# Constant key rows, stores that land past a stage border, and a PE order with 86 maxima ahead

## What was changed

The wait for the last stores of phase A is moved from the end of phase A to the start of phase B, on the queues of SyncE and GpSimd alone. The filling of the constant rows of the two key buffers leaves VectorE: the first buffer's is done by GpSimd at the start of phase A, the second's by GpSimd at the start of phase B, and PE waits for the second only at the first M of group 1. MAX_AHEAD goes from 120 to 86, and TENSOR_ORDER is another string with the same count of each letter. Two small tiles and the semaphores of the stores are allocated outside the phases.

```diff
--- before.py
+++ after.py
@@ -340,9 +340,7 @@
         group_done, acc_out = sem("group_done"), sem("acc_out")
         pair_done = sem("pair_done")
         bias_in, bias_done, gate_done = sem("bias_in"), sem("bias_done"), sem("gate_done")
-        pair_stored = [sem(f"pair_stored{s}") for s in range(QS)]
-        v_stored = [sem(f"v_stored{s}") for s in range(VS)]
-        g_stored = [sem(f"g_stored{s}") for s in range(ZS)]
+        pair_stored, v_stored, g_stored = c["pair_stored"], c["v_stored"], c["g_stored"]
         block = stack.enter_context(nc.Block())
         maxima_before = [sum(MAXIMA_IN[kind] for kind, _ in A_GROUPS[FIRST_MAXIMA_FROM:g]) for g in range(GROUPS + 1)]
 
@@ -449,13 +447,6 @@
             over_blocks(sp, body)
             sp.wait_ge(first_in, 16 * (3 * NQB + 4))
 
-            for s in range(QS):
-                sp.wait_ge(pair_stored[s], 16 * (NBLK * QK // QS + 1))
-            for s in range(VS):
-                sp.wait_ge(v_stored[s], 16 * (NBLK * TT // VS + 1))
-            for s in range(ZS):
-                sp.wait_ge(g_stored[s], 16 * (NBLK * 2 * TT // ZS + 1))
-
         @block.gpsimd
         def _(pool):
             future = c["future"]
@@ -463,6 +454,9 @@
             pool.wait_ge(future_done, 1)
             pool.affine_select(out=future[:, TB - P:TB], in_=future[:, TB - P:TB], compare_op=ALU.is_ge, fill=MASK,
                                base=0, pattern=[[-1, P]], channel_multiplier=1).then_inc(future_done, 1)
+            pool.wait_ge(future_done, 2)
+            nc.gpsimd.memset(c["ks_first"][3 * DH:P, :], M_UNIT).then_inc(future_done, 1)
+            pool.wait_ge(future_done, 3)
             pool.wait_ge(bias_in, 16)
 
             def body(i, u, last):
@@ -828,13 +822,13 @@
     return UNITS.index((qb, kt // 2 % 2 * 2, TT * qb // 2))
 
 
-MAX_AHEAD = 120
+MAX_AHEAD = 86
 VALUES_BEHIND, SUMS_BEHIND = 0, 0
 TENSOR_ORDER = """
-SMSSMSMMSSMSMMSVSSSUSMSSVSSMSMSSMMSVSMMSMSUSMMSSMVSMUUMSMSSMMVMSSVSMMSSMMSVSMMSMSMSMVSSMMSMSUSMM
-SSMSMSMSSUMSSMMSVSMMSSMMSUMSMSMMSMSVMSMSMVSSMMSVSUSMMSUUMMSSSMMVMSMSMSMSVSMSSVSMSMMSSVSMMSSMMSVM
-SSMSVSMSSVSSMMSMSSVSMSUSSMSMVMSSMSMVMSSUMSMSSUSMSMSMSUMSSMSMVSMUSMSMSMSVMMUSMSSMMVSMMMVSMMSSMSMV
-MMSMSSMVMSMSSMVMSMSMMSMSSMSMMVMMSMSMMVMSMMVMMSVSMMSMVMSSMSMVMSSMMVSMMVMSMSVMMSMSVMUMVMMUUUUUMM
+SMSMMMMSSMMSMSMSMSMVSSSMUSMSSVSMSSMSMSMSMSUMSSMSMVSMSVMSMUUMMSSMSMVMSSMMSMSVSSMMMSSVSMSSMMSVMSSS
+MVSMSMMSSSMSUSMSSMMSUSMMSSMSMVSMSMSMSMSUMSSMSMUMSSMMMSVSMMSUMSMVUSMMMSSMMVMSMMSMSVSMSSVMSSMMSVSS
+MSMVSSMSVSSSVMSSMMSSSVSMSUMSSVSSMSVMSMMSSUSMMSSUSSMMMSUSMSMSMVSUSMSMSVMUMSSMMSMVMMSSMMSMVMSMSSMS
+MMVMMSSMSMVMMSMVSSSMMVMSMMMVSMSMMVMSMMVSMMMSSMSMSMSMVMSSSMMVSMMVMMMVSSMMSVMSSMSSMMUMMVVMMUUUUU
 """
 
 
@@ -925,8 +919,7 @@
         psum = sb("psum", [P, 2, G, TB], F32)
         total = sb("total", [P, 2, G, TB], F32)
         mpart, future = c["mpart"], c["future"]
-        mpair = sb("mpair", [P, 2, G * TT], F16)
-        mrows = sb("mrows", [P, 2, DH], F16)
+        mpair, mrows = c["mpair"], c["mrows"]
         craw = sb("craw", [P, 2, TB], F32)
         sraw = sb("sraw", [P, 2, TB], F32)
         sums_in = sb("sums_in", [P, 2, G * TB // P], F32)
@@ -979,6 +972,15 @@
                         out.append((item[0], "first_scale", tiles // 4 - 1))
             return out
 
+        def phase_a_stores_landed(eng):
+
+            for s in range(QS):
+                eng.wait_ge(c["pair_stored"][s], 16 * (NBLK * QK // QS + 1))
+            for s in range(VS):
+                eng.wait_ge(c["v_stored"][s], 16 * (NBLK * TT // VS + 1))
+            for s in range(ZS):
+                eng.wait_ge(c["g_stored"][s], 16 * (NBLK * 2 * TT // ZS + 1))
+
         @block.sync
         def _(sp):
             def load(g, piece):
@@ -998,6 +1000,7 @@
                                      ).then_inc(group_in[u], 16)
 
             sp.sem_inc(group_in[0], LOADS * 16)
+            phase_a_stores_landed(sp)
             for g in range(1, B):
                 for piece in range(1 + NQB):
                     load(g, piece)
@@ -1046,6 +1049,11 @@
 
         @block.gpsimd
         def _(pool):
+            phase_a_stores_landed(pool)
+            for u in range(1, B):
+                nc.gpsimd.memset(ks[u][KD:P, :], M_UNIT).then_inc(init_done, 1)
+            pool.wait_ge(init_done, B - 1)
+
             def body(items):
                 for g, kind, *s in items:
                     if kind == "tile":
@@ -1129,9 +1137,6 @@
 
         @block.vector
         def _(dve):
-            for u in range(B):
-                nc.vector.memset(ks[u][KD:P, :], M_UNIT).then_inc(init_done, 1)
-            dve.wait_ge(init_done, B)
             lasts = [j for j in range(FIRST_MAXIMA) if MAXIMA[j][0] != MAXIMA[j + 1][0]]
             ends = lasts + [FIRST_MAXIMA - 1]
 
@@ -1215,7 +1220,6 @@
 
         @block.tensor
         def _(pe):
-            pe.wait_ge(init_done, B)
             pe.sem_inc(max_scored, FIRST_MAXIMA)
 
             def body(items):
@@ -1229,6 +1233,8 @@
                             wait(pe, max_taken, FIRST_MAXIMA)
                         if j == 0:
                             wait(pe, group_in[u], LOADS * 16 * (g // B + 1))
+                            if 0 < g < B:
+                                wait(pe, init_done, g)
                         width = P * (t + 1) if cb == qb else TB
                         n = g * N_M + j
                         wait(pe, max_taken, n + 1 - M_BANKS)
@@ -1437,6 +1443,11 @@
         c["vs_first"] = sb("vs0", [P, T // P, DH], F32)
         c["mpart"] = sb("mpart", [P, part_of(NQB, 0, 0)], F32)
         c["future"] = sb("future", [P, TB], F32)
+        c["mpair"] = sb("mpair", [P, 2, G * TT], F16)
+        c["mrows"] = sb("mrows", [P, 2, DH], F16)
+        c["pair_stored"] = [sem(f"pair_stored{s}") for s in range(QS)]
+        c["v_stored"] = [sem(f"v_stored{s}") for s in range(VS)]
+        c["g_stored"] = [sem(f"g_stored{s}") for s in range(ZS)]
         with ExitStack() as early:
             esb = lambda name, shape, dt: early.enter_context(nc.sbuf_tensor(name, shape, dt))
             c["w_qkv"] = esb("w_qkv", [P, 2, KC, NQKV], F16)
```

## The computation

```python
xn = _layernorm(x, axis=-1)                       # x: (2, 2048, 1024)
q = (xn @ Wq.T).reshape(b, t, 32, 32).transpose(0, 2, 1, 3)
k = (xn @ Wk.T).reshape(b, t, 8, 32).transpose(0, 2, 1, 3)
v = (xn @ Wv.T).reshape(b, t, 8, 32).transpose(0, 2, 1, 3)
q = q * cos + _rotate_half(q) * sin
k = k * cos + _rotate_half(k) * sin
qg = q.reshape(b, 8, 4, t, 32)
scores = jnp.einsum('bhgtd,bhkd->bhgtk', qg, k) / math.sqrt(32)
scores = jnp.where(causal, scores, finfo.min)
attn = jax.nn.softmax(scores, axis=-1)
ctx = jnp.einsum('bhgtk,bhkd->bhgtd', attn, v)
s = ctx.transpose(...).reshape(b, t, E) @ Wo.T
g = _silu((xn @ (qw * sw).T) + bias)
return x + s * g
```

## Baseline

| what | value |
|---|---|
| median of 3 runs | 2988.78 us (2987.21 to 2988.93) |
| the profiled execution | 2987.03 us |
| its span | 2985.3 us |
| PE busy | 2838.2 us (95%) |
| DVE (VectorE) busy | 2285.7 us (77%) |
| ACT (ScalarE) busy | 1719.7 us (58%) |
| POOL (GpSimd) busy | 1318.7 us (44%) |
| L1236 MATMUL p_max (M) | 814.0 us busy in 9976 instructions |
| L1249 MATMUL p_sc (S) | 820.6 us busy in 10240 instructions |
| L1158 TENSOR_REDUCE mpart<-p_max | 926.6 us, mean 680 ns |
| L1114 ACTIVATE prob<-p_sc | 1387.3 us in 2560 instructions |

### Its profile

One profiled execution on the slowest core, in us unless ns is written; L12 is line 12 of the kernel. 1 busy time (PEld: TensorE's weight loads), 2 busy tenths in 40 slices (PEclk: granted clock), 3 DMA queues, 4 the chain that ended last, 5 costly groups with the idle time before them and its releaser, 6 DMA issues. The chain is left out here.

```text
span 2985.3 us, 83679 instructions
## 1 busy us (share of the span) xinstructions
PE 2838.2 (95%) x34202; PEld 1333.5 (45%) x34202; DVE 2285.7 (77%) x5415; ACT 1719.7 (58%) x3084; POOL 1318.7 (44%) x1207
## 2 busy tenths in 40 slices
PE   4699999999979999999999999999999999879999
PEld 3355555555433444444444444444444443334444
DVE  8677776777579888888988888898898888424453
ACT  3332322322215798888889879888987987911110
POOL 1011111111103686686677668668766866810000
PEclk7799999999997999999999999999999999999999
DMA  6231222312312534543443453444345334467774
GB/s 253 82 103 58 92 88 88 102 59 85 83 62 85 116 79 90 113 87 80 100 99 83 91 123 81 90 100 95 72 100 118 78 90 90 113 199 257 247 250 151
DMA packets 187397, 330.59 MB, mean 111 GB/s; under 512 B 71936, under 2 KB 116992, under 8 KB 174464
## 3 DMA queue, kind: packets, MB, share of 16 engines
q1 hardware_dynamic: 159360, 174.11, 19.3%
q0 software_dynamic: 13824, 100.67, 16.9%
q10 hardware_dynamic: 13824, 50.34, 4.9%
HBM read 143.13 MB, written 80.22 MB: 75 GB/s over the span
## 5 line engine op out<-in xcount | busy, mean ns | idle before, releaser
L1114 ACT ACTIVATE prob<-p_sc,exp_scale 128x512 f32<-128x512 f32 (+3 forms) x2560 | 1387.3, 635 | 217.8 <-PE p_sc L1249 205.9
L1158 DVE TENSOR_REDUCE mpart<-p_max 128x1 f32<-128x512 f32 x1502 | 926.6, 680 | 104.6 <-PE p_max L1236 100.0
L1236 PE MATMUL p_max<-ks,qs 96*32 96x512 f16 (+3 forms) x9976 | 814.0, 354 | 29.4 <-DVEq L1143 14.4
L1249 PE MATMUL p_sc<-qs,ks 98*32 98x512 f16 (+3 forms) x10240 | 820.6, 349 | 7.9 <-ACT prob L1114 6.0
L1264 PE MATMUL p_val<-prob,vs 128*32 128x512 f32 (+3 forms) x5120 | 585.6, 530 | 7.6 <-POOL prob L1060 6.4
L1081 POOL TENSOR_TENSOR total<-prob 128x512 f32<-128x512 f32 x384 | 482.0, 1288 | 126.3 <-ACT prob L1114 124.8
L1161 DVE CUSTOM_DVE_ANT_0 p_max<-p_max,future 128x128 f32<-128x128 f32 x992 | 464.2, 515 | 84.6 <-PE p_max L1236 77.1
L1081 POOL TENSOR_TENSOR psum<-prob 128x512 f32<-128x512 f32 x384 | 491.0, 1381 | 22.5 <-DMA total<-psum 16.8
L1236 PEld LDWEIGHTS p_max<-ks,qs 96*32 96x32 f16 x9976 | 274.9, 96 | 432.9 <-DVE mpart L1158 175.2
L1249 PEld LDWEIGHTS p_sc<-qs,ks 98*32 98x32 f16 x10240 | 282.5, 95 | 415.0 <-ACT prob L1114 263.1
L747 PE MATMUL acc<-xt,w_qkv 128*128 128x512 f16 x1920 | 434.8, 380 | 1.2 <-ACT xt L659 1.2
(11 more groups left out here) (108 smaller groups left out, 2105.0 us busy)
## 6 DMA issues: line engine op xcount, KB each, us to landing
total<-psum POOLq DMA_DIRECT2D x96, 1024.0 KB, 7.9
qs<-q_pairs SPq DMA_DIRECT2D x192, 128.0 KB, 4.0
xin<-in_x SPq DMA_DIRECT2D x32, 512.0 KB, 4.1
q_pairs<-pair SPq DMA_DIRECT2D x64, 256.0 KB, 3.0
gate<-gout SPq DMA_DIRECT2D x64, 256.0 KB, 2.1
contexts<-craw SPq DMA_DIRECT2D x64, 256.0 KB, 2.0
gin<-gate ACTq DMA_DIRECT2D x32, 512.0 KB, 6.5
x_again<-in_x ACTq DMA_DIRECT2D x32, 512.0 KB, 9.5
```

Source lines behind the costliest of these rows:

```text
L1114: nc.scalar.activation(prob[:, step % P_GEN, h, o:TB], p_sc[n % S_BANKS][:, o:TB], ACT.Exp, scale=c["exp_scale"][:, 0:1]).then_inc(exp_don ...
L1158: nc.vector.reduce_max(into, bank[:, 0:TB], AX.X).then_inc(max_taken, 1)
L1236: ins = nc.tensor.matmul(p_max[n % M_BANKS][w:w + DH, 0:width], qs[u][0:KD, qb, h, t * P + w:t * P + w + DH], ks[u][0:KD, cb * TB:cb * TB ...
L1249: ins = nc.tensor.matmul(p_sc[n % S_BANKS][w:w + DH, o:TB], ks[u][0:KS, kt * P + w:kt * P + w + DH], qs[u][0:KS, qb, h, o:TB], start=True, ...
```

## Expected

PE was taken to bound nearly all of the attention, VectorE its start and ScalarE the last group. Terms of -22 (start), +8 (clock), +1 (last group) and zero (steady part) gave about -13 us: 2975 us, range 2960 to 2987.

## Timing with the edit

Change in run time: +0.83%.

The changed kernel took 3013.92 us (median of 4 runs, 3012.18 to 3015.28) against 2987.99 us (4 runs) of the kernel before: a ratio of 1.0083, with a 95% interval of 1.0070 to 1.0095. It is 0.8% slower, where a gain had been forecast. The span of the profiled execution grew from 2985.3 to 3010.5 us.

A forecast was written before the change was run, and what follows sets the result against it.

The forecast's parts named there:

- PE bounds the steady groups: Middle of the attention: PE sets the pace, busy 297.87 of 300 us.
- I take zero: Steady part of the attention: the new order changes nothing, as idle of 2.13 us in 300 shows little to win.
- the largest unknown: New order in the steady part: 16 groups share it, half a microsecond in each is 8 us either way.
- The last group costs 1 us more: Last group of the attention: the 34 maxima return there, PE's slack takes most, 1 us added.
- 20 to 24 us won before the first score: Attention's start: earlier PE start and 34 fewer maxima ahead bring the first score 20 to 24 us forward, not 26.
- The limit by the small DMA with the rows of maxima: Attention's start: rows issued behind the next group's loads may hold the first score at about 909 us.
- 8 us given back by the clock: After PE's restart: some 18 us more of the PE-bound stream runs at half speed, a loss of about 8 us.
- The strongest way to the other side: 16 groups: PE waits longer for reductions or exponentials, 1.5 us each, 24 us, about 3000 us; slower by over 0.2%: 0.07.

The follow-up runs named there:

- the border part alone: Changed kernel with the old order string and 120 maxima ahead, keeping GpSimd's constant-row filling and the later wait for stores: 2990.3 us, ratio 1.0011 to the kernel before.

## Review

### Why the prediction was wrong

The main cause of the 25 us is the new order, PE's string with its distance of 86: in it PE waits more for VectorE, which empties the three banks that the maxima are scored into. With the old order kept and only the border part changed, the kernel took 2990.3 us against 2989.11 of the kernel before; with the new order on top it took 3013.92. By the traces the changed kernel lost 17.3 us in the 14 steady groups, 12.6 us in the last group, 3.9 us in group 0 and 4.9 us in phase C, against 13.5 us won before the first score. Of the last group's loss, runs isolated 10.7 us. In the steady groups late starts of maxima behind VectorE grew by 21.6 us, and late starts of scores fell by 3.6. The string and the distance can't be priced singly (the new string with 120 ahead took 3100.4 us, the old one with 86 ahead 3190.88), and which feature of the string puts VectorE behind is not shown.

- PE bounds the steady groups: right. Late starts of all kinds were 3.0 us of a period of 105.7 before and 4.3 of 107.0 after; the rest is PE's own stream.
- "I take zero" for the steady part: this step failed. It had been named as the largest unknown, with half a microsecond either way; it measured 1.24 us a group, 17.3 us in 14. The size of the unknown was read from PE's idle time, 2.13 us in 300, as if little could be lost. But a wait that is shorter than the matmul before it lies under PE's busy time. Over five periods with the same matmuls, no kind of them longer by more than 3 ns on average, PE's busy time rose from 525.06 to 528.38 us and its idle time from 3.55 to 6.17. The Trainium skill states in "Perfetto Trace Analysis", section "Identifying the Most-Contended Engine", that TensorE's matmul busy share is a poor measure of how near it is to its roof. The trace agrees, by that rise of 3.3 us for the same matmuls.
- The last group costs 1 us more, as PE has slack there: this step failed too, with 12.6 us measured. PE's slack was real (busy 16.95 of 20 us), but the maxima need VectorE in turn, and VectorE also scales the first output block for phase C there, after waits for its DMA (2.63 us at the first stop of PE). With 120 ahead the group's maxima end at its 40th, before most of that work; with 86 they run until the 74th, and PE stood for 4.72, 1.31, 3.31 and 3.19 us at them. With the scaling the group took 132.6 us in the new order and 118.0 in the old one; in kernels that leave the scaling out, and with it the attention branch of the first 512 output rows, it took 110.7 and 106.8. The difference between the orders fell from 14.6 to 3.9 us.
- 20 to 24 us won before the first score: mis-sized, 13.5 us measured. The border began 5.8 us earlier as forecast (892.97 against 898.81 us) and 34 fewer maxima were found ahead. The limit by the small DMA with the rows of maxima was seen, but put at about 909 us; PE waited 12.02 us for it, until 915.81 us. It stands behind a 4096 KB load that took 15.6 us to land: the load's packets of 32 KB ran from 903.23 to 915.81 us, and the first packet of 64 bytes, which are the rows', started at 913.90 us. In the kernel before that packet started at 913.56 us, hidden by the 54 maxima that were still being found. The four kernels with 86 ahead that were run all had their first score between 915.3 and 916.5 us. The Trainium skill states in "DMA: Bandwidth & Descriptors", section "Queues, rings and completion order", that on each DMA engine the descriptors of a ring are consumed in their order; the trace agrees, the transfers of 2 KB issued from 901.14 us, behind that load, were waited for until 915.81 us.
- 8 us given back by the clock, from 18 us more of the stream at half speed: mis-sized, in the right direction. PE was granted 0.50 until 925.42 us, 32.5 us after its restart at 892.97, against 35.0 us before. As the first score came later than forecast, 9.6 us of scores ran at half speed instead of 4.5, which costs at most 2.6 us (half of 5.1, an estimate). Group 0 grew by 3.9 us in all, with what the new order costs any group in it.
- The strongest way to the other side, PE waiting longer for reductions, 1.5 us in each group and 24 us in all: this is what came. Maxima started 1.5 us later in each steady group and scores 0.3 us less late, 1.2 us net, with the last group's 12.6 us on top. A chance of 0.07 was too small for it.
- Phase C, of which nothing was said, took 4.9 us longer. With the border part alone it took 9.2 us longer, with VectorE waiting 141.4 us for the contexts' DMA instead of 135.0. All seven kernels with the border part took 353 to 360 us in it, against 349.0 in the one profile of the kernel before. By its code the change does nothing there but allocate tiles and semaphores elsewhere. Single profiles are compared, the runs of the kernel before spread over 8.5 us (2983.51 to 2992.0), and no run tests a cause, so it stays open.

### What to carry to other kernels

A fixed issue order and the distance between its streams are one object: measure the period from first score to first score for each pair (here 105.7 and 107.0 us for the two matched pairs, 112.7 and 118.3 for the mixed ones). Busy shares hide waits that are shorter than a matmul; the steps from start to start show them. When work moves into a stage because its engine has slack there, look at every engine that this work needs and at what else is queued on them: an in-order VectorE that waits for a DMA stopped PE with only three banks between them. Look at what a small transfer on the critical path is issued behind; here it stood behind a load of 4096 KB, and PE waited 12 us for it at the start of the attention. A kernel that issues it first was not run.

### What was not expected of the hardware

TensorE's granted clock stood at 0.50 (1.2 GHz) from 889.45 to 933.82 us in the kernel before, though the engine worked again from 898.81 us and was busy 27.53 of the 31 us from 898 to 929 us. In the kernel after it stood there from 887.87 to 925.42 us; the engine worked again from 892.97 us and stood for 12.02 us in between.
